# First layer of a graph network: W1 applied in the setup, 1/std in the build, weight parts summed in the attention, masks beside the aggregate

**Profile.** How to read it: one execution, slowest core, us unless ns; L and a number is a source line. 1 busy time by engine, 2 the same in 40 slices (tenths; PEclk the granted TensorE clock), 3 DMA queues, 4 the chain that set the end, 5 groups by cost and what they waited for, 6 DMA issues and landing times.

```text
span 1198.8 us, 16597 instructions
## 1 busy us (share of the span) xinstructions
PE 1061.5 (89%) x5880; PEld 690.4 (58%) x5880; DVE 639.3 (53%) x1835; ACT 417.3 (35%) x711; POOL 144.5 (12%) x112
## 2 busy tenths in 40 slices
PE   1388877799999999899999999999996998899998
PEld 0155655455544455477777777775544797555443
DVE  6999998920289400166656666565539426600032
ACT  2412343200063410265556655553335503610000
POOL 0000000035544300000000000002306203000000
PEclk9999988799999999999999999999998999999999
DMA  5003899987760100100000000008001023100001
GB/s 160 0 0 108 222 241 246 237 302 257 272 228 36 35 18 18 35 1 2 1 1 1 2 1 1 2 2 309 0 1 44 1 90 126 36 1 0 9 35 42
DMA packets 67231, 93.64 MB, mean 78 GB/s; under 512 B 5145, under 2 KB 56032, under 8 KB 67158
## 3 DMA queue, kind: packets, MB, share of 16 engines
q1 hardware_dynamic: 67158, 92.65, 25.4%
HBM read 58.03 MB, written 34.60 MB: 77 GB/s over the span
## 4 chain that ended last, share of the span: by engine, by line
PE 72%; DVE 13%; issue 5%; DMA 5%; ACT 3%; SPq 1%; POOL 0%; DVEq 0%; ACTq 0%; POOLq 0%
PE PS L687 7%; PE PS L504 7%; PE PS L670 7%; PE PS L837 7%; PE PS L642 7%; PE PS L471 7%; PE PS L872 6%; PE PS L613 5%; PE PS L542 5%; DMA edge_parts<-X 4%; PE PS L515 3%; DVE R L1138 2%; PE PS L599 2%; DVE stats L991 2%; PE PS L799 2%
## 5 line engine op out<-in xcount | busy, mean ns | idle before, releaser
L471 PE MATMUL PS<-HT,R 125*128 125x313 bf16 x636 | 141.4, 359 | 48.4 <-DVE HT L1015 24.8
L1127 DVE CUSTOM_DVE_ANT_0 HT<-PS,CD 128x1250 f32<-128x1250 f32 (+1 forms) x80 | 116.4, 1455 | 67.8 <-issue 67.8
L471 PEld LDWEIGHTS PS<-HT,R 125*128 x636 | 98.4, 172 | 91.9 <-issue 71.5
L670 PE MATMUL PS<-K,HT 128*128 128x128 f32 (+2 forms) x800 | 111.7, 278 | 15.8 <-DVE R L1138 15.0
L1409 ACT ACTIVATE HT<-HT,soft 128x1250 f32<-128x1250 f32 (+1 forms) x80 | 107.1, 1339 | 10.5 <-DVE soft L1130 3.1
L670 PEld LDWEIGHTS PS<-K,HT 128*128 128x128 f32 (+2 forms) x800 | 83.4, 140 | 43.5 <-DVE R L1138 24.2
L1389 ACT COPY R<-PS 128x512 f32<-128x512 f32 (+1 forms) x120 | 64.7, 574 | 120.1 <-PE PS L670 118.2
L1030 DVE TENSOR_SCALAR HT<-BC,HT 125x314 bf16<-125x314 f16 x316 | 92.6, 362 | 14.1 <-PE PS L471 11.4
L642 PE MATMUL PS<-R 64*128 64x512 f32 (+3 forms) x480 | 94.8, 527 | 3.1 <-DVE soft L1127 3.1
L687 PE MATMUL PS<-R 128*64 128x128 f32 (+2 forms) x1600 | 94.3, 273 | 0.0
L1307 ACT COPY X<-PS 128x626 f32<-128x626 f32 x80 | 51.0, 692 | 119.7 <-PE PS L471 74.2
(11 more groups left out here) (211 smaller groups left out, 1377.7 us busy)
## 6 DMA issues: line engine op xcount, KB each, us to landing
edge_parts<-X SPq DMA_DIRECT2D x160, 156.5 KB, 5.0
X<-edge_parts SPq DMA_DIRECT2D x15, 626.0 KB, 5.6
R<-edge_parts SPq DMA_DIRECT2D x15, 626.0 KB, 6.0
CD<-edge_sums SPq DMA_DIRECT2D x1, 6250.0 KB, 21.3
CD<-edge_parts SPq DMA_DIRECT2D x10, 469.5 KB, 4.8
CD<-edge_parts SPq DMA_DIRECT2D x3, 1565.0 KB, 10.9
X<-in_x SPq DMA_DIRECT2D x2, 2304.0 KB
edge_sums<-X SPq DMA_DIRECT2D x5, 625.0 KB, 5.9
```

The source lines that it names most:

```text
L471: return mm(bank(b0 + h, QUART), stat, hot, start=first, stop=True, skip_group_check=True)
L670: m = nc.tensor.transpose(PS[0:rows(j), o:o + n], Pb[u % 2][a][0:n, j * P:j * P + rows(j)], ident[0:n, 0:n])
L1127: ve.tensor_tensor_reduce(Pb[s][a][0:n], PS[0:n, a * N:(a + 1) * N], cd[0:n, t, :], 1.0, -3e38, ALU.add, ALU.max, soft[0:n, s, a:a + 1]).t ...
```

**Starting point.**

| | before |
|---|---|
| median of 3 runs | 1208.05 us (1207.19 to 1210.04) |
| the profiled execution's own time | 1200.62 us |
| its span | 1198.8 us |
| TensorE busy | 1061.5 us (89%) |
| VectorE busy | 639.3 us (53%) |
| ScalarE busy | 417.3 us (35%) |
| GpSimd busy | 144.5 us (12%) |
| TensorE busy in 0 to 60 us | 14.78 us |
| VectorE busy in 0 to 60 us | 47.21 us |
| DMA share in 157 to 232 us, the end of the build | 0.99 |

**Computes.**

```python
h = relu(layernorm(x))                        # x is 1250 x 512
x = x + L0(h, edge_index)                     # 40,000 edges
h = relu(layernorm(x)); x = x + L1(h, src, dst)             # attention over the edges, 8 heads
h = relu(layernorm(x)); x = x + L2(h, edge_weight, edges)   # weighted messages
h = relu(layernorm(x)); x = x + L3(h, edge_index)           # mean of neighbours

def L0(x, edge_index, eps, W1, b1, W2, b2, gamma, beta):
    i, j = edge_index
    agg = segment_sum(x[j], i)
    h = (1 + eps) * x + agg
    h = relu(h @ W1.T + b1) @ W2.T + b2
    return layernorm(h) * gamma + beta
```

**Change tried.** H takes relu(x - mean) @ W1.T, which is made in the setup: ScalarE centres the rows, TensorE transposes them (`turn_r`) and multiplies by W1 (`times_w1`), between the other small products of the setup. ScalarE multiplies each row by 1/std during the build (`unit_scale`), where it now also takes the row sums of the counts (`degrees`). The aggregate's PSUM is evicted once, with the bias and relu. Masks are made tile by tile while the last quarter of the aggregate runs. The weight parts are loaded, summed and stored in 40 pieces during the projections and the attention, and not beside the aggregate. The loads at the start have another order and more semaphores.

```diff
-        x_sum, x_nmean, x_sq, x_std, x_nmr = deg, invdeg, wsum, winv, valid
+        x_nmean, x_sq, x_std = invdeg, wsum, winv
...
+        h_t = [CD[:, 6300 + q * D:6300 + (q + 1) * D].rearrange("p (k n) -> p k n", k=KF) for q in range(2)]
+        squares = CD[:, 7324:7324 + T * D].rearrange("p (t o) -> p t o", t=T)
+        PART_SLOTS = 3
+        parts = [[b[:, o + q * QUART:o + (q + 1) * QUART] for q in range(3)] for b, o in ((BC, 2 * P), (WB, 0), (WB, 3 * QUART))]
...
@@ -168,8 +172,6 @@
         self_cols = X[:, :, :].rearrange("p t o -> p (t o)")[:, 3840:3840 + N]
         winbuf = [X[:, :, :].rearrange("p t o -> p (t o)")[:, q * GH * QUART:(q + 1) * GH * QUART] for q in range(WB_N)]
         key_base = HT[:, 4860:4860 + 2 * NW]
-        stage = [[X[:, :, :].rearrange("p t o -> p (t o)")[:, q * NQ:(q + 1) * NQ] for q in range(3)],
-                 [R0[:, o:o + NQ] for o in (2048, 8840, 10092)]]
...
+            def load_x(t0, t1, name):
+                sp.dma_start(X[:, t0:t1, :], A["x"][t0 * P:t1 * P, :].rearrange("(t p) f -> p t f", p=P)).then_inc(sem(name), 16)
+            def load_last_x():
+                sp.dma_start(X[0:rows(T - 1), T - 1, :], A["x"][(T - 1) * P:N, :]).then_inc(sem("x_in"), 16)
+            sp.dma_start(growI, A["dst_rows"]).then_inc(sem("rows_in"), 16)
+            sp.dma_start(K1[:, :], A["k1"][:, 0:NK1]).then_inc(sem("rows_in"), 16)
+            load_x(0, 2, "x_in0")
+            sp.dma_start(ew, A["weight_cols"]).then_inc(sem("edges_in"), 16)
+            sp.dma_start(dstI, A["dst_cols"]).then_inc(sem("edges_in"), 16)
             sp.dma_start(srcI, A["src_cols"]).then_inc(sem("edges_in"), 16)
-            sp.dma_start(dstI, A["dst_cols"]).then_inc(sem("edges_in"), 16)
-            sp.dma_start(ew, A["weight_cols"]).then_inc(sem("edges_in"), 16)
-            sp.dma_start(growI, A["dst_rows"]).then_inc(sem("edges_in"), 16)
-            sp.dma_start(K1[:, :], A["k1"][:, 0:NK1]).then_inc(sem("edges_in"), 16)
-            sp.dma_start(K2, A["k2"]).then_inc(sem("edges_in"), 16)
-            sp.dma_start(iota, A["iota"]).then_inc(sem("edges_in"), 16)
-            sp.dma_start(key_base, A["k1"][:, NK1:NK1 + 2 * NW]).then_inc(sem("edges_in"), 16)
-            def load_x(name):
-                sp.dma_start(X[:, 0:T - 1, :], A["x"][0:(T - 1) * P, :].rearrange("(t p) f -> p t f", p=P))\
-                    .then_inc(sem(name), 16)
-                sp.dma_start(X[0:rows(T - 1), T - 1, :], A["x"][(T - 1) * P:N, :]).then_inc(sem(name), 16)
-            load_x("x_in")
+            sp.dma_start(wa4, A["L0_W1T"].rearrange("(k p) o -> p k o", p=P)).then_inc(sem("l0_w_in"), 16)
+            sp.dma_start(K2, A["k2"]).then_inc(sem("x_in1"), 16)
+            load_x(2, 5, "x_in1")
+            load_x(5, T - 1, "x_in")
+            load_last_x()
+            sp.dma_start(iota, A["iota"]).then_inc(sem("x_in"), 16)
+            sp.dma_start(key_base, A["k1"][:, NK1:NK1 + 2 * NW]).then_inc(sem("x_in"), 16)
             sp.dma_start(bias_col[:, 0:4], A["L0_b1"]).then_inc(sem("x_in"), 16)
             sp.dma_start(bias_col[:, 4:6], A["L1_b1"]).then_inc(sem("x_in"), 16)
             sp.dma_start(bias_col[:, 6:7], A["L0_eps"].to_broadcast([P, 1])).then_inc(sem("x_in"), 16)
             for k in range(2):
                 sp.dma_start(bias_col[:, 7 + k:8 + k], A["L2_bm"][k * P:(k + 1) * P].rearrange("(p o) -> p o", o=1))\
                     .then_inc(sem("x_in"), 16)
-            sp.dma_start(wa4, A["L0_W1T"].rearrange("(k p) o -> p k o", p=P)).then_inc(sem("l0_w_in"), 16)
             def move_window(w):
...
             load_counts(T - 1)
-            sp.wait_ge(sem("l0_h"), T)
-            load_parts(0)
             sp.wait_ge(sem("base_used"), BASES * NG)
@@ -355,32 +373,23 @@
             for i, n in enumerate(("L0_b2", "L0_gamma", "L0_beta")):
                 sp.dma_start(bc0[:, i, :], rep(n, D)).then_inc(sem("bc_in"), 16)
-            load_parts(1)
-            for t in range(T):
-                sp.wait_ge(sem("tile_summed"), 2 * t + 2)
-                sp.dma_start(dram_w[t * P:(t + 1) * P, :], stage[t % 2][0][:, 0:N]).then_inc(sem("w_out"), 16)
-                if t + 2 < T:
-                    sp.wait_ge(sem("w_out"), 16 * (t + 1))
-                    load_parts(t + 2)
-                elif t == T - 2:
-                    sp.wait_ge(sem("w_out"), 16 * (t + 1))
-                    sp.wait_ge(sem("eps"), 2 * T)
-                    load_x("x_in")
-            sp.wait_ge(sem("l0_h1_ps"), KF)
+            load_x(0, 7, "x_in")
+            sp.wait_ge(sem("hw"), T)
+            sp.wait_ge(sem("l0_w_in"), 32)
+            for p in range(PAIRS):
+                sp.dma_start(wa4[:, :, p * P:(p + 1) * P],
+                             A["wqkv"][p][:, 2 * KF * P:3 * KF * P].rearrange("p (k o) -> p k o", k=KF))\
...
-            for p in range(PAIRS):
-                sp.dma_start(wa4[:, :, p * P:(p + 1) * P],
-                             A["wqkv"][p][:, 2 * KF * P:3 * KF * P].rearrange("p (k o) -> p k o", k=KF))\
-                    .then_inc(sem("wv_in"), 16)
             load_qk(0)
             load_qk(1)
-            sp.wait_ge(sem("l0_mm"), T)
-            sp.dma_start(wb4, A["L1_Wo"].rearrange("(k p) o -> p k o", p=P)).then_inc(sem("l1_w_in"), 16)
             for p in range(2, PAIRS):
                 sp.wait_ge(sem("q_ps"), p - 1)
                 load_qk(p)
@@ -388,21 +397,35 @@
             sp.dma_start(w1b, A["L1_W1"].rearrange("(k p) o -> p k o", p=P)).then_inc(sem("l1_w_in"), 16)
             sp.dma_start(w2b, A["L1_W2"].rearrange("(k p) o -> p k o", p=P)).then_inc(sem("l1_w_in"), 16)
+            sp.wait_ge(sem("l0_mm"), T)
+            sp.wait_ge(sem("l0_upd"), T)
+            for c in range(PART_SLOTS - 1):
+                load_parts(c)
+            for c in range(4 * T):
+                if c + PART_SLOTS - 1 < 4 * T:
+                    if c > 0:
+                        sp.wait_ge(sem("w_out"), 16 * c)
+                    load_parts(c + PART_SLOTS - 1)
+                sp.wait_ge(sem("tile_summed"), 2 * c + 2)
+                store_sum(c)
+            sp.wait_ge(sem("w_out"), 16 * 4 * T)
+            sp.dma_start(wb4, A["L1_Wo"].rearrange("(k p) o -> p k o", p=P)).then_inc(sem("l1_w_in"), 16)
...
-            sp.wait_ge(sem("w_out"), 16 * T)
-            sp.dma_start(cd, dram_w.rearrange("(t p) n -> p t n", p=P)).then_inc(sem("w_back"), 16)
+            sp.dma_start(cd, dram_w.rearrange("(t p) n -> p t n", p=P)).then_inc(sem("c_back0"), 16)
...
+            def turn_r(t):
+                n = rows(t)
+                pe.wait_ge(sem("l0_r"), t + 1)
+                if t > 0:
+                    pe.wait_ge(sem("h_t"), t)
+                for k in range(KF):
+                    i = nc.tensor.transpose(bank(3)[:, k * P:k * P + n], H[0:n, t, k * P:(k + 1) * P], ident[0:n, 0:n])
+                i.then_inc(sem("h_t_ps"), 1)
+            def times_w1(t):
+                n = rows(t)
+                pe.wait_ge(sem("h_t"), t + 1)
+                if t >= 2:
+                    pe.wait_ge(sem("hw"), t - 1)
+                for k in range(KF):
+                    i = mm(bank(t % 2)[0:n], h_t[t % 2][:, k, 0:n], wa4[:, k, :], start=k == 0, stop=k == KF - 1)
+                i.then_inc(sem("hw_ps"), 1)
+            chunk_rows()
+            turn_r(0)
+            largest_weight()
+            weight_shift()
+            pe.wait_ge(sem("l0_w_in"), 16)
+            between = {0: [turned_keys], 2: [ranges], 3: [trips_per_group], 4: [trip_ends], 5: [gathered_keys]}
+            for t in range(T):
+                if t + 1 < T:
+                    turn_r(t + 1)
+                times_w1(t)
+                for f in between.get(t, []):
+                    f()
...
@@ -465,7 +544,9 @@
                 if w % LOADS == 0:
                     loaded = groups_of(w, mybir.EngineType.PE)
                 d, n1 = loaded[w % LOADS]
-                b0 = GH * (w % PS_N)
+                b0 = build_bank(w)
+                if w == 1:
+                    pe.wait_ge(sem("hw"), T)
...
@@ -496,30 +577,15 @@
             for f in range(KF):
                 b0 = 3 * (f % 2)
                 if f >= 2:
-                    pe.wait_ge(sem("l0_agg_ev"), f - 1)
+                    pe.wait_ge(sem("l0_h1_ev"), f - 1)
                 for t in range(T):
                     if f == 0:
                         pe.wait_ge(sem("eps"), t + 1)
                     for j, (s0, sn) in enumerate(CH):
                         i = mm(bank(b0 + j, sn), H[0:rows(t), t, f * P:(f + 1) * P], cd[0:rows(t), t, s0:s0 + sn],
                                start=t == 0, stop=t == T - 1, skip_group_check=True)
-                i.then_inc(sem("l0_agg_ps"), 1)
...
-            pe.wait_ge(sem("l0_w_in"), 16)
-            pe.wait_ge(sem("l0_agg_ev"), KF)
-            feature_major(KF, KF, lambda k, f: wa4[:, k, f * P:(f + 1) * P], lambda k, s0, sn: at[:, k, s0:s0 + sn],
-                          "l0_h1_ps", "l0_h1_ev")
```

(206 more changed lines are left out.)

56 lines of the change are left out of this document (25 added, 31 removed).

**After the run.** The edit saved 2.4% of the run time.

The changed kernel takes 1177.85 us (median of 4, 1176.43 to 1179.85), the kernel before 1207.62 us in the same comparison. The ratio is 0.9755 [0.9738, 0.9772]: faster by 27.5 to 31.6 us.

The account below looks back on a forecast made before the run. TensorE was taken to set the end where the change acts, VectorE to end the setup. Terms -35 (W1 and eviction), -3 (setup), +1 (ScalarE in build), +2 (sums in attention) gave -35 us: 1173 us, between 1160 and 1188.

Parts of the forecast that it names:

- The main term: Between aggregate and W2 product: one eviction and the whole W1 product leave TensorE's path, 35.2 us less.
- The setup ends on VectorE: Setup: ends on VectorE, not TensorE; W1 product and transposes, near 30 us, fit beside VectorE's tables; 3 us shorter.
- The reordered loads: Setup: VectorE waits until 10.30 us for eight loads; reordering, with the 1/std chain off VectorE, saves 3 us.
- ScalarE's added work in the build: Build: ScalarE's added scaling and row sums cost 0 to 2 us, since transfers hold that stretch.
- The masks beside the last quarter of the aggregate: Aggregate's last quarter, 22 us: masks must fit there; VectorE ends some 4 us behind, as late as before; counted 0.
- The sums beside the attention: Attention: summing weight parts puts GpSimd beside VectorE; TensorE waits on VectorE's copies now and then, 2 us lost.
- The feared way to slower: Attention: sharing with GpSimd costs 1 us more per unit, 40 units add 40 us, 1213 us; slower by over 0.2%: 0.03.

**Why the prediction was right, and where two of its terms were not.**

The forecast was 1173 us (1160 to 1188), 35 us faster; measured were 1177.85 us, 29.8 us faster. The kernel is faster because the W1 product and one eviction no longer stand between the aggregate and the W2 product, and because the masks and the weight sums that ran beside them were moved in the same change: from the aggregate's start to the projections it takes 161.1 us and not 196.6. Direction and main mechanism held; the range of 15 us to the slow side took in a setup that was 11.7 us off.

- **The main term, 35.2 us for the W1 product and one eviction off the path: the size was right, the reason for it half told.** From the aggregate's start to the start of the projections the kernel before took 196.6 us and the changed one 161.1 us, 35.5 us less. But the product was not alone there. In the kernel before the last mask ended at 362.84 us, right ahead of the first row of the tail and 6.6 us after the start of the W2 product, and in a second profile of it (with the trip counters of the build bounded by a bit mask, as in every experiment) the chain of waits ran through the masks and not through the last three quarters of W1. The prediction found the masks a new place and counted them at nothing; of the sums it priced the new place and not the old one, where they ended 28 us behind the aggregate. With W1 moved alone, masks left behind the aggregate and weight sums beside it, the stage took 192.9 us (197.9 us in its counterpart of before) and the whole kernel 1212.57 us, slower than before, 1.0052 [1.0030, 1.0075]. With only the masks put back behind the aggregate it took 1198.47 us, with only the sums put back beside it 1201.78 us, against 1182.51 us for the full change; all of these have the bit mask. The kernel before takes 1208.84 us with it, so of 26.3 us of gain 10.4 us are left with the masks back, 7.1 us with the sums back and none with both. **So the gain comes from the three moves together: the W1 product had covered the masks and the sums, and its 35 us can be had only once both are out of the way.** The other two moves without W1 were not run; from the rows of that second profile they could bring 2 to 4 us, an estimate.
- **"The setup ends on VectorE", 3 us shorter: wrong, and this is the step that failed.** The build's first matmul comes at 63.95 us, 8.7 us later than at 55.24 us. The product was sized at "near 30 us" with its transposes, all of it beside VectorE's tables. Its ten tiles take 3.44 us of matmuls and 0.44 us of transposes each, about 39 us, and TensorE doesn't start the second tile's transposes before 20.23 us: they wait for ScalarE to evict the first tile's, which stands behind the mean of the third tile in its queue, and that tile's load lands at 18.86 us. Work of 39 us, with the setup's own small products between, from 20.23 us on must end behind VectorE's 55 us; the 33.83 us that the product took behind the aggregate were in view as its size. With three quarters of it left out the build started at 53.70 us and not at 64.15, TensorE then waiting 8.55 us for VectorE, and the time fell by 9.6 us (against the same kernel with the whole product; its four runs spread over 8 us). That shows the give-back and its place.
- **The reordered loads, part of the 3 us: half of it was there, and unused.** VectorE started at 3.61 us and not at 10.30 us. It then waited 5.30 us for the edges and, later, 4.35 us for small products queued behind three tiles of W1, so its first rows for the build came at 58.97 us. Only with three quarters of the product left out did the setup end on VectorE, at 53.70 us against 55.24: 1.5 us earlier, not 3.
- **ScalarE's added work in the build, 0 to 2 us: right.** The build took 177.3 us before and 177.5 us after, with ten scalings of 0.72 us and ten row sums of 1.26 us more on ScalarE.
- **The masks beside the last quarter of the aggregate cost nothing: right.** The last mask falls between rows of the tail, and from the start of the W2 product to the projections it takes 73.7 us, before 72.9 us. They are cheap there because GpSimd is silent: 0.81 + 1.46 us a tile, where before they took 1.29 + 1.74 us on the mean; with the sums put back beside them they, with their copies, took 20.6 us more.
- **The sums beside the attention, 2 us lost: they cost nothing.** In stretches of 80 us of the attention TensorE was busy 72.31, 76.52 and 76.53 us before and 72.31, 76.53 and 76.53 us after. The feared way to slower, 1 us more per unit, did not happen, since the read of scores and mask kept its 1.455 us (1.454 us).

With the measured terms the sum is -35.5 + 8.7 + 0.2 + 0 = -26.6 us, against -27.5 to -31.6 us by the interval. It leaves out 3.7 us by which the profiled execution of the changed kernel was slower from the projections on; the pair with the bit mask has no such difference (775.1 us before, 774.3 us after), so they are put down to the execution and not to the change. What is left of the distance lies within what executions scatter by and was not traced further. Part of the later start is taken up in the build: with the product cut to a quarter the build started 10.45 us earlier but the aggregate only 7.7 us.

**What to carry to other kernels.**

Work that looks like the path may be the cover of other work: before crediting its whole length, lay every engine's work in that stretch end to end without it, here some 25 us of masks on VectorE and the sums on GpSimd, which ended 28 us behind the aggregate. A chain of waits names one engine even where another is as late; a second execution can name the other. Moved work needs a start as well as a size; the operand that lands last plus the work's own length, measured where it stood, must end ahead of the stage's old end. And a queue is in order: small products that another engine waits for belong ahead of large ones.

**What the runs showed of the hardware.**

GpSimd and VectorE hold each other up, and by kind of operation. Beside GpSimd's sums in SBUF a VectorE copy of 128x128 took 2.78 us and not 0.22 us, a minimum of two SBUF tensors 3.98 us and not 1.46 us, and GpSimd's own addition up to 4.00 us in the same run and not 2.83 us. The read of PSUM and one SBUF tensor in the attention did not change, 1.455 and 1.454 us, beside additions of 0.74 us. The Trainium skill, "SBUF — State Buffer", section "SBUF: two separate sides", calls the pair of ports that the two engines share "an exclusive lock, not a bandwidth split", held for a whole instruction by whichever starts first. The traces agree: the excess of 2.5 us is nearly one whole GpSimd addition of 2.83 us, the addition that begins at 315.04 us, inside a minimum that runs from 314.61 to 316.07 us, ends 2.70 us after that minimum, and between two such rows others of the same kind take their short time.

The 512-column fp32 product cost 0.86 us (3.44 us for four) in the setup at a granted clock of 1.00, that is at 2.4 GHz. The granted clock in the build was 0.92 before and 0.89 after (means over the whole stage), and the build was as long.
